# Eight-channel attentions: the split of the negative maxima moved from DVE to POOL

**Trace summary.** How to read it: one execution, slowest core, us unless ns; L and a number is a source line. 1 busy time by engine, 2 the same in 40 slices (tenths; PEclk the granted TensorE clock), 3 DMA queues, 4 the chain that set the end, 5 groups by cost and what they waited for, 6 DMA issues and landing times. The chain is left out here.

```text
span 7586.7 us, 243512 instructions
## 1 busy us (share of the span) xinstructions
PE 6405.2 (84%) x103081; PEld 3733.4 (49%) x103082; DVE 4128.8 (54%) x6547; ACT 3136.6 (41%) x5611; POOL 1355.9 (18%) x1171
## 2 busy tenths in 40 slices
PE   7998898676998899799889988997998777698676
PEld 3444665224664566366546645663665232354222
DVE  3444111665664566366546646663665465344776
ACT  4554333453444444444434444444444354222333
POOL 1322000002331233033213312330332000000111
PEclk9999898788999999899999999998999778798777
DMA  0000000001221222022112212220221000000000
GB/s 25 0 0 0 23 0 0 12 10 40 63 61 29 54 62 63 21 61 63 45 36 61 63 27 55 62 64 19 60 61 44 5 0 6 17 0 0 8 0 11
DMA packets 485793, 233.66 MB, mean 31 GB/s; under 512 B 101240, under 2 KB 478592, under 8 KB 484872
## 3 DMA queue, kind: packets, MB, share of 16 engines
q1 hardware_dynamic: 485648, 231.48, 12.4%
HBM read 35.46 MB, written 4.19 MB: 5 GB/s over the span
## 5 line engine op out<-in xcount | busy, mean ns | idle before, releaser
L1651 DVE TENSOR_TENSOR ffn_mn<-ffn_s_ps,ffn_tab 128x1024 f32<-128x1024 f32 x768 | 887.9, 1217 | 271.5 <-ACT ffn_sq L1512 271.4
L1618 POOL TENSOR_TENSOR ffn_qr<-ffn_mn 128x512 f32<-128x512 f32 x384 | 479.3, 1270 | 2283.8 <-PE ffn_s_ps L1351 2246.1
L1317 PE MATMUL ffn_s_ps<-ffn_xs,ffn_wp 128*128 (+1 forms) x1536 | 763.7, 643 | 123.0 <-ACT ffn_xs L1499 62.2
L1518 ACT ACTIVATE ffn_ot<-ffn_st_ps 128x512 f32<-128x512 f32 x384 | 210.7, 595 | 1078.2 <-PE ffn_st_ps L1374 1078.0
L1351 PE MATMUL ffn_s_ps<-ffn_kr,ffn_qr 32*32 32x64 f32 x49152 | 600.6, 229 | 62.6 <-issue 62.6
L1351 PEld LDWEIGHTS ffn_s_ps<-ffn_kr,ffn_qr 32*32 32x32 f32 x49152 | 540.7, 104 | 131.4 <-issue 110.4
L409 ACT ACTIVATE attn_e<-attn_st_ps 128x512 f32<-128x512 f32 x768 | 416.8, 594 | 375.7 <-PE attn_st_ps L329 372.7
L1669 DVE TENSOR_REDUCE ffn_mx<-ffn_s_ps 128x16 f32<-128x1024 f32 x192 | 235.1, 1225 | 580.2 <-PE ffn_s_ps L1351 580.2
L1317 PEld LDWEIGHTS ffn_s_ps<-ffn_xs,ffn_wp 128*128 128x128 f32 x1536 | 295.7, 203 | 499.5 <-issue 462.6
L1512 ACT ACTIVATE ffn_sq<-ffn_s_ps 128x1024 f32<-128x1024 f32 x384 | 393.4, 1026 | 323.4 <-PE ffn_s_ps L1317 323.2
L1008 PE MATMUL ffn_h_ps<-ffn_xs,ffn_w 128*128 128x512 f32 x1024 | 485.3, 621 | 33.6 <-ACT ffn_xs L1049 25.1
(11 more groups left out here) (260 smaller groups left out, 11060.3 us busy)
## 6 DMA issues: line engine op xcount, KB each, us to landing
ffn_vw<-ffn_vs SPq DMA_DIRECT2D x1152, 130.0 KB
ffn_vw<-ffn_vs SPq DMA_DIRECT2D x384, 65.0 KB
ffn_vw<-ffn_vs SPq DMA_DIRECT2D x384, 32.5 KB
ffn_wp<-f_wp SPq DMA_DIRECT2D x25, 384.0 KB, 3.1
ffn_w<-f_w SPq DMA_DIRECT2D x3, 2048.0 KB
ffn_wm<-f_wm SPq DMA_DIRECT2D x6, 580.5 KB, 3.7
ffn_wo<-f_wo SPq DMA_DIRECT2D x24, 128.0 KB, 2.0
x_res<-x_t SPq DMA_DIRECT2D x1, 2048.0 KB
```

The costliest lines, as they stand in the source:

```text
L1317: mm = pe.matmul(s_ps[:, 2 * a + z, :], w_qk[:, a, z, :], xs[:, at_group(g)], start=True, stop=True)
L1618: add = pool.tensor_tensor(dst, two(mn[:, a, 0, z, :]), two(mn[:, a, 1, 1 - z, :]), ALU.add)
L1651: op = ve.tensor_tensor(both(mn[:, a, k, :, :]), both(s_ps[:, 2 * a:2 * a + 2, :]), tab[:, a, k, :, :].unsqueeze(2).to_broadcast([128, 2, ...
```

**Old kernel.**

| | us |
|---|---|
| median of 3 runs | 7590.15 |
| lowest and highest | 7582.16, 7602.56 |
| the profiled execution | 7588.69 |
| its span | 7586.7 |

**Computes.**

```python
def _L2_attn_ref(x, Wq, bq, Aq, Bq, Wk, bk, Ak, Bk, Wv, bv, Av, Bv, Wo, bo, Ao, Bo):
    EMBED = 128
    HEADS = 16
    HEAD_DIM = EMBED // HEADS
    ...
    Q = _lora_linear(x, Wq, bq, Aq, Bq).reshape(N, S, HEADS, HEAD_DIM)
    K = _lora_linear(x, Wk, bk, Ak, Bk).reshape(N, S, HEADS, HEAD_DIM)
    V = _lora_linear(x, Wv, bv, Av, Bv).reshape(N, S, HEADS, HEAD_DIM)
    energy = jnp.einsum('nqhd,nkhd->nhqk', Q, K) / jnp.sqrt(jnp.float32(HEAD_DIM))
    attn = jax.nn.softmax(energy, axis=-1)
    out = jnp.einsum('nhqk,nkhd->nqhd', attn, V).reshape(N, S, EMBED)
    return _lora_linear(out, Wo, bo, Ao, Bo)
```

**Patch.** The cast and the subtraction that split the maxima are issued by POOL instead of DVE. POOL waits for DVE's two maxima of the unit, and from the third unit of a group on for PE's turn of the unit two before, then increments a semaphore of its own that nobody waits for, and runs the two operations with the same shapes. Since `negmax` has two buffers, DVE's first maxima of a unit now wait for POOL's split of the unit two before. PE waits for the same semaphore as before. The loop over the groups on POOL now runs in all three attentions.

```diff
--- before.py
+++ after.py
@@ -169,10 +169,10 @@
         m_ps = s.ps("m", [128, 512])
         (loaded, zeroed, xs_ready, proj_done, bias_ready, high_ready, qk_ready, v_done, v_ready, s_done, max_ready,
          mhi_ready, mpad_ready, mt_done, q2_ready, st_done, e_ready, pv_done, rden_ready, on_ready, ot_done,
-         ot_ready, y_done, x_added, aux, tmp_ready, otr_ready, toks_done) = s.sems(
+         ot_ready, y_done, x_added, aux, tmp_ready, otr_ready, toks_done, split_begun) = s.sems(
             "loaded zeroed xs_ready proj_done bias_ready high_ready qk_ready v_done v_ready s_done max_ready "
             "mhi_ready mpad_ready mt_done q2_ready st_done e_ready pv_done rden_ready on_ready ot_done "
-            "ot_ready y_done x_added aux tmp_ready otr_ready toks_done")
+            "ot_ready y_done x_added aux tmp_ready otr_ready toks_done split_begun")
         n_load = 6
         if project:
             wo, wob = s.sb("wo", [128, D]), s.sb("wob", [128, 1])
@@ -441,14 +441,23 @@
             pool.memset(v[:, :, :, :], 0.0).then_inc(zeroed, 1)
             pool.wait_ge(zeroed, START + 2)
             pool.memset(v[:, :, :, 8:16], 1.0).then_inc(zeroed, 1)
-            if not rope:
-                return
+            def split_maxima(g, u):
+                pool.wait_ge(max_ready, START + g * 16 + 2 * u + 2)
+                if u >= 2:
+                    pool.wait_ge(mt_done, START + g * 8 + u - 1)
+                pool.sem_inc(split_begun, 1)
+                pool.tensor_copy(mpad[:, u % 2, :, :, 24], negmax[:, u % 2, :, :]).then_inc(mhi_ready, 1)
+                pool.wait_ge(mhi_ready, START + g * 8 + u + 1)
+                pool.tensor_tensor(mpad[:, u % 2, :, :, 25], negmax[:, u % 2, :, :], mpad[:, u % 2, :, :, 24], ALU.subtract).then_inc(mpad_ready, 1)
+
             with pool.Fori(0, NG) as g:
                 if rope:
                     for i in range(8):
 
                         pool.wait_ge(t_ready, START + g * 16 + 2 * i + 2)
                         pool.tensor_tensor(t1[:, i % 2, :], t1[:, i % 2, :], t2[:, i % 2, :], ALU.add).then_inc(sum_ready, 1)
+                for u in range(8):
+                    split_maxima(g, u)
 
         @block.vector
         def _(ve):
@@ -465,17 +474,11 @@
 
             def pair_maxima(g, u, pair):
                 ve.wait_ge(s_done, START + g * 16 + 2 * u + pair + 1)
+                if pair == 0:
+                    ve.wait_ge(mpad_ready, START + (g * 8 + u - 1 if u >= 2 else g * 8))
                 src = s_ps[:, 2 * pair:2 * pair + 2, :].rearrange("p j (t k) -> p j t k", t=2)
                 dst = negmax[:, u % 2, :, 2 * pair:2 * pair + 2].rearrange("p t j -> p j t")
                 ve.tensor_reduce(dst, src, X_AXIS, ALU.max, negate=True).then_inc(max_ready, 1)
-
-            def split_maxima(g, u):
-                ve.wait_ge(max_ready, START + g * 16 + 2 * u + 2)
-                if u >= 2:
-                    ve.wait_ge(mt_done, START + g * 8 + u - 1)
-                ve.tensor_copy(mpad[:, u % 2, :, :, 24], negmax[:, u % 2, :, :]).then_inc(mhi_ready, 1)
-                ve.wait_ge(mhi_ready, START + g * 8 + u + 1)
-                ve.tensor_tensor(mpad[:, u % 2, :, :, 25], negmax[:, u % 2, :, :], mpad[:, u % 2, :, :, 24], ALU.subtract).then_inc(mpad_ready, 1)
 
             def split(g, i):
 
@@ -533,7 +536,6 @@
                 vv.then_inc(v_ready, 1)
                 pair_maxima(g, 0, 0)
                 pair_maxima(g, 0, 1)
-                split_maxima(g, 0)
                 for u in range(9):
                     if u < 8:
 
@@ -545,7 +547,6 @@
                     if u < 7:
                         pair_maxima(g, u + 1, 0)
                         pair_maxima(g, u + 1, 1)
-                        split_maxima(g, u + 1)
                     if 0 < u < 8:
                         normalise(g, u - 1, first)
                     if u in out_slots and not first:
```

**Estimate beforehand.** The prediction took the attention units as bound by a loop between DVE and PE. A longer POOL chain, +18 us, and earlier DVE adds and copies, -6 us, summed to +12 us: 7602 us, range 7580 to 7642.

**After the run.** New time over old: 1.0095, so slower.

The changed kernel took 7663.06 us, median of 4 runs (7655.60 to 7676.19), against 7595.15 us before (7582.16 to 7602.56, 4 runs): 68 us more by the medians, ratio 1.0095, 95% interval 1.0077 to 1.0112. The forecast was 7602 us.

What follows compares the result with a forecast made beforehand.

Steps and rivals of the forecast that it cites:

- no change as the likeliest case: Whole kernel: time within 0.3% of before, chance 0.60; faster by over 0.3% had 0.08, slower 0.32.
- Where the change acts: DVE-PE loop of the attentions: q2 waits for PE's turn, so taking 0.45 us from DVE brings nothing by itself.
- The length of POOL's chain: Split from maxima to its end on POOL: about 0.6 us against 0.45 on DVE, +0.15 us per exposed unit.
- The number of exposed units: PE's weight load waits for the split in 119 of 192 units; the longer chain there costs +18 us.
- The gain on the residual adds and copies, -6 us: Units where PE waits for DVE's adds (14) or copies (some 30): DVE comes perhaps 0.2 us sooner on average, -6 us.
- The strongest way to the other side: POOL's small operations take hardly over 0.1 us, chain no longer than DVE's, only the shorter DVE queue's gain left: 7580 us.

**Why the prediction was wrong.**

The prediction was 7602 us, in a range of 7580 to 7642, with no change as the likeliest case. Measured were 7663.06 us against 7595.15, slower by 0.95%, outside the range. Slower by over 0.3% had been given a chance of 0.32. Two steps failed above all: the length of POOL's chain was put at half of what it adds, and PE's clock was left out of the sum.

**Where the change acts: right.** The prediction said that the split stands on a chain from DVE's maxima over PE's turn to the next q2, and that taking 0.45 us from DVE brings nothing by itself, since the turn takes as long as the normalisation that DVE does meanwhile. With the split left on DVE and PE's turn delayed by 0.285 us through four semaphore increments on POOL, the kernel took 7677.66 us and lost 1.02%, as much as the changed kernel with its 0.276 us (0.95%), although DVE had all its work and POOL touched no data. What DVE does less is not on the path; the delay is.

**The length of POOL's chain: mis-sized.** The prediction made it 0.6 us against 0.45, +0.15 us. It was 0.724 against 0.448, +0.276 us. The two operations were estimated well (0.2 us each; 0.218 and 0.233 us). The way between them was not: 0.194 us from the end of the maxima to the cast (forecast about 0.1, the increment included) and 0.081 us between cast and subtraction (forecast 0.06). The increment is the larger part of the first. With it and the second wait taken out, so that the first operation itself waited for the maxima, that operation started 0.079 us after them, and the kernel took 7622.88 us and lost 0.38% and not 0.95%. The Trainium skill, in Perfetto Trace Analysis, section Identifying Dependency Chains, says that an instruction that waits for several engines may have an EventSemaphore instruction put ahead of it to carry further waits. The trace agrees, only that here it is the kernel's own increment: it stands in the trace as an EventSemaphore instruction with both waits, begins 0.035 us after the maxima and takes 0.043 us, and the cast starts only 0.116 us after it has ended.

**The number of exposed units: about right.** The prediction took 119 of the 192 units; at 0.276 us they are 33 us. With PE's gap filled with extra matmuls in both kernels, which raised the clock, the q2 starts inside the groups were 35 us further apart in sum after the change than before.

**The gain on the residual adds and copies, -6 us: absent.** DVE is free for the normalisation 0.45 us sooner after the maxima, but then waits for the turned values, which PE delivers no sooner. PE's waits behind DVE's adds and copies were 32.1 and 34.3 us before and 32.9 and 34.9 us after.

**PE's clock: left out, and about half of the loss.** The prediction had no term for it. These attentions run at one level of the clock or the other by turns. In the first group of the first attention, with units of 3.52 us, PE had full clock from 1381.6 us to the last unit (1402.0); with units of 3.80 us it had it from 1378.0 and fell to half at 1391.6, in the middle of the group; PE's idle time before each turn had gone from 0.25 to 0.62 us. The granted clock fell from 0.80, 0.78 and 0.78 to 0.72, 0.73 and 0.76 in the three attentions, and the median matmul of the values went from 403 to 631 ns. A unit at full clock took 3.52 us before and 3.79 after, most of those at half clock 4.56 to 4.57 in both; 98 of 168 ways from one q2 to the next had full clock before and 65 after. With six extra matmuls ahead of each turn, in both kernels, the clock was 0.89, 0.87 and 0.80 before the change and 0.86, 0.83 and 0.87 after it, and the change cost 25 us by the medians (0.39% or 30 us by the ratios) in place of 68. Among the runs of one kernel, time goes with the granted clock at some 4.0 us for 0.001 of its mean; at an equal clock the change cost 31 us (plus or minus 7), and with the extra matmuls in both kernels 32 us (4). So, as an estimate, about 30 us are the chain itself and the other 35 to 40 us go with the clock. The Trainium skill, in TensorE: Matmul & The Clock Gate, Part 1, gives the two levels as 1.2 and 2.4 GHz. The trace agrees in that its records of the granted clock hold two values alone, 1.0 and 0.5; the same matmul of the values took 376 ns at its fastest and 637 at its slowest.

**The strongest way to the other side** was named as POOL's small operations being as quick as a memset. They were not (0.218 and 0.233 us against 0.1), and the risk lay on the slow side, where the range ended at 7642 us. By its own -6 us that way leads to 7584 us and not to the 7580 that it gives.

The main cause of the measured 68 us: the way from DVE's maxima over POOL to PE's turn is 0.276 us longer than that over DVE alone, in a loop that takes 3.52 us in a steady unit at full clock and is run through by 192 units. Directly that costs some 30 us, and through the idle time that it leaves on PE it lowers PE's clock, which costs somewhat more than that again. Shortening that way to 0.171 us over that of before left the mean clock nearly as it was (0.9058 against 0.9065) and cut the loss to 29 us; putting 0.285 us into the kernel before took the clock to 0.8955 and made 77 us.

**What to carry to other kernels.**

Before work is moved off a busy engine, look at whether the result is awaited at once: here DVE had no idle time in a steady unit, and yet its 0.45 us were free only in name, since PE's turn stood beside them. Price a hop to another engine as the waits, the increments and the gap between dependent operations together (here 0.276 us more for the same two small operations), and if it is made, let the first operation carry the wait itself. In a loop whose granted clock lies between the levels, a lengthened chain can cost more than its own length: here about twice as much at 0.276 us, and hardly more at 0.171 us. So look at the granted clock by stage before and after. The Trainium skill, in Perfetto Trace Analysis, section Optimizing Scalar/DVE Operations, says that offloading from a saturated DVE may make sense and adds that with GpSimd it might not help, because of a shared read port. Here it did not help either, but for another reason. The port shows nothing: beside an operation of DVE, POOL's cast (47 units) and subtraction (62 units) took 217 and 232 ns at the median, and 218 and 233 ns in the other units. What cost time was the latency.

**What the runs showed of the hardware.**

- A semaphore increment on POOL is not free on a chain: with one that carried two waits ahead of the cast, POOL's first operation started 0.194 us after the maxima, and 0.079 us without it and its second wait. A detour over POOL with four increments in a row made the way from DVE's split to PE's turn 0.285 us longer.
- Small operations on 128 x 8 elements: 0.218 us (cast) and 0.233 us (subtraction) on POOL, 0.185 and 0.194 us on DVE; between two dependent ones 0.081 us on POOL and 0.035 us on DVE.
- Filling idle time of PE with matmuls whose result nobody reads paid in the changed kernel: 1008 extra matmuls made it 33 us faster (7630.55 against 7663.06 us). In the kernel before they did not pay (7605.75 against 7594.72 us).
- The loss was not in proportion to the delay: by the ratios 29 us for 0.171 us, 72 us for 0.276 us, 77 us for 0.285 us. At an equal clock, by estimate, it was 26, 31 and 36 us (plus or minus 3, 7 and 8).
